# A four-layer transformer step on one core: pair weights made between attention items, keys transposed back on TensorE, and probability transposes placed between score products

### What does this kernel compute?

```
x = x + L0_xattn(ctx, layernorm(x), ...)
x = x + L0_ffn(layernorm(x), ...)            # 8 experts, top 2
x = x + L1_xattn(layernorm(x), ctx, ...)     # causal, gated
x = x + L1_ffn(layernorm(x), ...)            # 8 experts, top 2, GELU

def L0_xattn(tokens, latents):               # 16 heads of 64
    lat = layer_norm(latents, ln_l_g, ln_l_b)
    kv_in = concat([layer_norm(tokens, ln_m_g, ln_m_b), lat])   # 768 rows for each batch
    q = lat @ Wq;  k, v = split(kv_in @ Wkv)
    attn = softmax(q @ k.T / 8)              # for each head and batch, 256 x 768
    return concat_heads(attn @ v) @ Wout
```

### Which lines change?

The first item now waits only for batch 0's keys and the weights of head pair 0. The weights of pairs 1 to 7 are transposed, multiplied and split between items; the order of the first eight items becomes two heads for each batch in turn. Keys are centred and scaled on ScalarE, transposed on TensorE, multiplied by the norm's weights as per-partition columns, and the untransposed keys are got by transposing those back on TensorE. From item 8 on, a half's six transposes stand between and behind its later score products. Probability buffers have four slots instead of two, the loads of the second layer's weights are cut in halves and start at item 8, and the hardware loops are written out.

```diff
+            def pair_T(p):                  # tensor engine
+                pe.wait_ge((w_rest_loaded if p else w_first_loaded), 48)
+                if p:
+                    pe.wait_ge(q_low_ready, pair_T_item(p) + 2)
+                c = p * P
+                transpose(WT_PS[:, 0, :], wq_sb[:, c:c + P])
+                transpose(WT_PS[:, 1, :], wkv_sb[:, c:c + P])
+                transpose(WT_PS[:, 2, :], wkv_sb[:, HEADS * DH + c:HEADS * DH + c + P]).then_inc(pair_wT_made, 1)
...
+            def keys_back(b):
...
+                for i in range(KT):
+                    last = transpose(PT_PS[:, i * P:(i + 1) * P], early[:, b * NK + i * P:b * NK + (i + 1) * P])
+                last.then_inc(kv_made, 1)
...
+            def scores_and_probs_T(n, j, m, i):
+                scores_waits(n, j)
+                score_term(n, j, 0, 0, 512)
+                score_term(n, j, 0, 512, NK)
+                score_term(n, j, 1, 0, 512)
+                probs_T_waits(m, i)
+                probs_T_tile(i, 0)
+                score_term(n, j, 1, 512, NK)
+                probs_T_tile(i, 1)
+                score_term(n, j, 2, 0, 512)
+                probs_T_tile(i, 2)
+                score_term(n, j, 2, 512, NK).then_inc(scores_ready, 1)
+                for t in range(3, KT):
+                    last = probs_T_tile(i, t)
+                last.then_inc(probsT_made, 1)
...
-            with pe.Fori(1, ITEMS // 8 - 1) as p:
-                for k in range(8):
-                    item(p * 8 + k, k, p * 2)
...
+            keys_T(0, 0)
+            pair_T(0)
+            keys_T(0, 1)
+            pair_AB(0, 0)
+            pair_AB(0, 1)
+            queries(0)
+            for n in range(ITEMS):
+                if n < PAIR_ITEMS:
+                    scores(n, 0)
+                else:
+                    scores_and_probs_T(n, 0, n - 1, 1)
+                if n in keys_items:
+                    keys_T(keys_items[n], 0)
+                    keys_T(keys_items[n], 1)
+                if n in keys_back_items:
+                    keys_back(keys_back_items[n])
+                if 1 <= n < PAIR_ITEMS:
+                    probs_T(n - 1, 1)
+                if n >= 2:
+                    attend(n - 2, 1)
+                if n + 1 < ITEMS:
+                    queries(n + 1)
+                if n < PAIR_ITEMS:
+                    scores(n, 1)
+                else:
+                    scores_and_probs_T(n, 1, n, 0)
+                if n in pairs_T:
+                    pair_T(pairs_T[n])
+                if n in pairs_AB:
+                    pair_AB(pairs_AB[n], 0)
+                    pair_AB(pairs_AB[n], 1)
...
```

More of the change, by code:

```diff
@@ L257, in _ @@
[L257 to L263, removed]
+            pair_weights(0, 1, w_first_loaded)
@@ new lines, in _, with small_loads @@
+            load(sp, x_cur[:, QT:NT, :], A["x"].rearrange("b (j p) d -> p (b j) d", p=P)[:, QT:NT, :], x_loaded[1])
+            for b in range(1, B):
+                load(sp, ctx_sb[:, b, :, :], ctx_v[:, b, :, :], ctx_loaded[b])
+            sp.wait_ge(ctx_loaded[1], 16)
+            pair_weights(1, NPAIR, w_rest_loaded)
+            def small_loads():
+                for i, name in enumerate(("L0_ffn_w_gate", "L1_ffn_router_w")):
+                    load(sp, small[:, i * D:(i + 1) * D], A[name], small_loaded)
+                load(sp, b1n[:, :], A["L1_ffn_b1"].rearrange("e (t p) -> (e t) p", p=P), small_loaded)
+                for i, name in enumerate(("L1_xattn_norm_w", "L1_xattn_gate_b", "L1_ffn_ln_w", "L1_ffn_ln_b")):
+                    load(sp, rows1[:, i, :], A[name].partition_broadcast(P), rows1_loaded)
+                load(sp, rb_row[:, :], A["L1_ffn_router_b"].partition_broadcast(P), rows1_loaded)
+                load(sp, qk1w[:, 0, :], A["L1_xattn_q_w"], qk1w_loaded)
+                load(sp, qk1w[:, 1, :], A["L1_xattn_k_w"], qk1w_loaded)
+                load(sp, qk1w[:, 2, :], A["L1_xattn_gate_w"], qk1w_loaded)
@@ new lines, in _, with half_in, half_out @@
+            w_in_v = A["L0_ffn_w_in"].rearrange("e (t p) d -> p e t d", p=P)
+            def half_in(e, i):
+                t = slice(i * FT // 2, (i + 1) * FT // 2)
+                load(sp, w_in_sb[:, e, t, :], w_in_v[:, e, t, :], w_in_loaded)
+            def half_out(e, i):
+                f = slice(i * FF // 2, (i + 1) * FF // 2)
+                load(sp, w_out_sb[:, e, f], A["L0_ffn_w_out"][e][:, f], w_out_loaded)
+            sp.wait_ge(probs_ready, 2 * PAIR_ITEMS)
+            small_loads()
@@ L264, in _ @@
+            for e in range(E):
+                half_in(e, 0)
+                half_in(e, 1)
+            for e in range(E):
+                half_out(e, 0)
+                half_out(e, 1)
             for e in range(2):
@@ L269, in _ @@
                 load(sp, b2d[t * E:(t + 1) * E, t, :], A["L1_ffn_b2"], b2_loaded)
[L271 to L275, removed]
+            for e in range(2, E):
+                sp.wait_ge(expert_wT_made, 2 * e - 2)
+                load(sp, w1n[:, e % 2, :, :], w1_v[:, e, :, :], w1_loaded[e % 2])
+                load(sp, w2n[:, e % 2, :], w2_v[:, e, :], w2_loaded[e % 2])
             for c in range(2, 4):
@@ L303, in first_rsqrt @@
[L303 to L339, removed]
@@ L453, in attended_high @@
-            def attended_high(n, k):
-                act.wait_ge(attended_made, n + 1)
-                nc.scalar.copy(yh[:, k % 2, :], Y_PS).then_inc(attended_high_ready, 1)
-            def item(n, k, start=3, last=False):
-                if start >= 1:
-                    probs_T_high(n - 1, k - 1, 1)
-                exponentials(n, k, 0, start == 0)
-                if start == 0:
-                    kv_high(B - 1)
-                if start >= 2:
-                    attended_high(n - 2, k)
-                if not last:
-                    queries_high(n + 1, k + 1)
-                probs_T_high(n, k, 0)
-                exponentials(n, k, 1, start == 0)
@@ L473, in _, with probs_T_high @@
-            for k in range(8):
-                item(k, k, start=min(k, 3))
-            with act.Fori(1, ITEMS // 8 - 1) as p:
-                for k in range(8):
-                    item(p * 8 + k, k)
-            for k in range(8):
-                item(ITEMS - 8 + k, k, last=k == 7)
+                                     accum_out=den[:, 2 * (n % 8) + j, :]).then_inc(probs_ready, 1)
+            def probs_T_high(n, j):
+                act.wait_ge(probsT_made, n * 2 + (j + 1))
+                nc.scalar.copy(probs_slot(n, 0)[:, :, j * P:(j + 1) * P],
+                               PT_PS[:, 0:NK].rearrange("p (i q) -> p i q", i=KT)).then_inc(probsT_high_ready, 1)
@@ new lines, in _ @@
+            keys_T(0, 1)
+            pair_AB(0)
+            for k in range(2):
+                normalise_keys(1, k, 3)
+            queries_high(0)
+            for k in range(2):
+                normalise_keys(2, k, 4)
+            for n in range(ITEMS):
+                if n in keys_items:
+                    keys_T(keys_items[n], 0)
+                    keys_T(keys_items[n], 1)
+                if n and n in keys_back_items:
+                    keys_back_high(keys_back_items[n])
+                if n >= 1:
+                    probs_T_high(n - 1, 1)
+                exponentials(n, 0)
+                if n == 0:
+                    keys_back_high(0)
+                if n >= 2:
+                    attended_high(n - 2)
+                if n + 1 < ITEMS:
+                    queries_high(n + 1)
+                if n in pairs_T:
+                    pair_T(pairs_T[n])
+                if n in pairs_AB:
+                    pair_AB(pairs_AB[n])
+                if n == 0:
+                    keys_T(1, 0)
+                    keys_T(1, 1)
+                if n == 1:
+                    keys_back_high(1)
+                probs_T_high(n, 0)
+                exponentials(n, 1)
+                if n == 2:
+                    for k in range(2):
+                        normalise_keys(B - 1, k, B + 1)
@@ L629, in _ @@
                 expert(s, s, first=True)
-            with act.Fori(1, E // 2 - 1) as i:
-                for s in range(2):
-                    expert(i * 2 + s, s)
-            for s in range(2):
-                expert(E - 2 + s, s, last=s == 1)
+            for e in range(2, E):
+                expert(e, e % 2, last=e == E - 1)
             act.wait_ge(norm_rstd_ready, 5)
@@ L745, in queries_low, with key_stats, latents, minus_means @@
-            def queries_low(n, k):
+            def key_stats(b, split=False):
+                lat, tok = slice(b * KT + CT, (b + 1) * KT), slice(b * KT, b * KT + CT)
+                def latents():
+                    dve.wait_ge(x_loaded[min(b, 1)], 16)
+                    for j in range(QT):
+                        stats_of(x_cur[:, QT * b + j, :], b * KT + CT + j)
+                def minus_means(part):
+                    step(nc.vector.tensor_scalar(minus_mean[:, part], mv[:, part, 0], -1.0, None, ALU.mult))
```

(245 more changed lines are left out.)

459 lines of the change are left out of this document (179 added, 280 removed).

### Where does the old version spend its time?

The page is one execution under the profiler, slowest core; times in us unless marked ns, Lnnn a source line. Parts: engine busy times, 40 slices in busy tenths (PEclk is TensorE's granted clock), DMA queues, the critical chain, the costliest instruction groups (busy, mean ns, idle before and its releaser), DMA issues.

```text
span 614.0 us, 13787 instructions
## 1 busy us (share of the span) xinstructions
PE 569.4 (93%) x4917; PEld 455.9 (74%) x4917; DVE 515.4 (84%) x1191; ACT 362.9 (59%) x728; POOL 60.1 (10%) x88
## 2 busy tenths in 40 slices
PE   4567999999999999999999999999998979999994
PEld 3455888888888888888888888888855758577773
DVE  2976888888888888888888888886597877999998
ACT  1436676666766667666676666765465464356542
POOL 1682000000000000000000000000053020000002
PEclk8669999999999999999999999999989998999998
DMA  8434000000000000000000000000000010112001
GB/s 221 140 105 167 2 2 1 1 2 0 0 0 0 0 0 0 0 0 0 0 0 0 0 1 1 1 1 2 2 1 1 1 62 9 35 36 69 0 2 35
DMA packets 15539, 13.83 MB, mean 23 GB/s; under 512 B 928, under 2 KB 12048, under 8 KB 15504
## 3 DMA queue, kind: packets, MB, share of 16 engines
q1 hardware_dynamic: 11248, 11.27, 5.9%
q10 hardware_dynamic: 4256, 2.10, 1.5%
HBM read 12.84 MB, written 0.52 MB: 22 GB/s over the span
## 4 chain that ended last, share of the span: by engine, by line
PE 80%; DVE 14%; ACT 2%; DMA 2%; issue 2%; ACTq 1%; POOL 1%; DVEq 0%
PE ps L1209 20%; PE ps L1134 16%; PE ps L1231 7%; PE ps L1233 7%; PE ps L1232 7%; PE ps L1491 2%; PE ps L1493 2%; PE ps L1492 2%; PE ps L1476 2%; PE ps L1478 2%; PE ps L1477 2%; DMA ctx_sb<-in_ctx 2%; DVE kvf L721 1%; PE ps L1295 1%; PE ps L1246 1%
## 5 line engine op out<-in xcount | busy, mean ns | idle before, releaser
L443 ACT CAST pth<-ps 128x768 f16<-128x768 f32 x128 | 102.3, 799 | 120.6 <-PE ps L1134 120.6
L788 DVE TENSOR_TENSOR ptl<-ps,pth 128x768 f16<-128x768 f32 x128 | 122.5, 957 | 27.1 <-ACT pth L443 26.3
L782 DVE TENSOR_REDUCE neg_max<-ps 128x1 f32<-128x768 f32 x128 | 121.3, 948 | 0.8 <-PE ps L1209 0.2
L450 ACT ACTIVATE probs<-ps,neg_max 128x768 f32<-128x768 f32 x128 | 115.7, 904 | 3.7 <-DVE neg_max L782 2.7
L1134 PE MATMUL ps<-ident,probs 128*128 128x128 f32 x812 | 111.1, 273 | 4.1 <-ACT probs L450 2.7
L1134 PEld LDWEIGHTS ps<-ident,probs 128*128 128x128 f32 x812 | 92.6, 141 | 20.6 <-ACT probs L450 3.9
L1209 PE MATMUL ps<-kv,qkh 128*128 128x512 f16 (+1 forms) x512 | 104.7, 327 | 0.9 <-ACT qkh L425 0.6
L1233 PE MATMUL ps<-pth,kv 128*128 128x256 f16 x384 | 104.7, 273 | 0.0
L1232 PE MATMUL ps<-ptl,kv 128*128 128x256 f16 x384 | 104.7, 273 | 0.0
L1231 PE MATMUL ps<-pth,kv 128*128 128x256 f16 x384 | 104.6, 273 | 0.0
L1209 PE MATMUL ps<-kv,qkl 128*128 128x512 f16 (+1 forms) x256 | 62.9, 327 | 0.0
(11 more groups left out here) (190 smaller groups left out, 989.0 us busy)
## 6 DMA issues: line engine op xcount, KB each, us to landing
w<-in_L_ffn_w_out SPq DMA_DIRECT2D x1, 2048.0 KB, 9.8
w1n<-in_L_ffn_w SPq DMA_DIRECT2D x8, 256.0 KB, 3.4
w2n<-in_L_ffn_w SPq DMA_DIRECT2D x8, 256.0 KB, 3.6
ctx_sb<-in_ctx ACTq DMA_DIRECT2D x4, 256.0 KB, 9.7
w<-in_L_xattn_Wkv SPq DMA_DIRECT2D x1, 768.0 KB, 10.9
x_cur<-in_x ACTq DMA_DIRECT2D x1, 512.0 KB, 4.6
w<-in_L_xattn_Wq SPq DMA_DIRECT2D x1, 384.0 KB, 9.2
w<-in_L_xattn_Wout SPq DMA_DIRECT2D x1, 384.0 KB, 10.5
```

The costliest lines, as they stand in the source:

```text
L443: nc.scalar.copy(pth[:, k % 2, :, j * P:(j + 1) * P], PT_PS[:, 0:NK].rearrange("p (i q) -> p i q", i=KT)).then_inc(probsT_high_ready, 1)
L450: nc.scalar.activation(probs[:, j, :], S_PS[j][:, 0:NK], ACT.Exp, bias=neg_max[:, j:j + 1], accum_out=den[:, 2 * (k % 8) + j, :]).then_inc ...
L782: nc.vector.tensor_reduce(neg_max[:, j:j + 1], S_PS[j][:, 0:NK], op=ALU.max, axis=AX.X, negate=True).then_inc(max_ready, 1)
L788: nc.vector.tensor_tensor(ptl[:, k % 2, :, q], PT_PS[:, 0:NK].rearrange("p (i q) -> p i q", i=KT), pth[:, k % 2, :, q], ALU.subtract).then ...
```

### What were the times without the change?

| what | us |
|---|---|
| median time | 615.3 |
| profiled execution, span | 614.0 |
| TensorE busy | 569.4 (93%) |
| VectorE busy | 515.4 (84%) |
| ScalarE busy | 362.9 (59%) |
| GpSimd busy | 60.1 (10%) |
| chain that ended last: TensorE / VectorE | 80% / 14% |

### What was predicted before the run?

Bound by a chain through the context load and VectorE until the first score products, by TensorE from the steady pace on. 615.3 - 18 (start) + 11 (loop waits and pair weights) = 608 us, 8 in 10 between 594 and 626.

### What happened to the run time?

Change in run time: +7.1%.

The changed kernel takes 659.2 us (median of 3 runs, 658.76 to 659.78) against 615.3: 7.1% slower, ratio 1.0709 with a 95% interval of 1.069 to 1.0729. Its profiled execution has a span of 657.4 us against 614.0.

The account below looks back on a forecast made before the run.

Parts of the forecast that it names:

- which wait closes the loop: In the loop: first transpose, scores, drain, maximum and exponential make 3.0 us per half against 2.94; 56 items cost plus 6 to 12.
- pair weights: Inside the loop: six pairs' weights add about 1 us each, less what idle time absorbs; plus 4 us.
- strongest way to the other side: In the loop: copies ahead of maximum and exponential stretch halves to 3.2 us; loop 29 us longer, kernel about 630 us.
- early start: Before item 8: item 0's scores at 16 us instead of 42.5, item 8 near 77 instead of 95.5; minus 18 us.
- TensorE's work per half does not shrink: In the loop: six transposes go at 0.11 us each, and the last of them also takes 0.11.

Follow-up runs that it names:

- six transposes ahead: The changed kernel with all six transposes of a half together ahead of the last three score products, instead of three between them and three behind: 672.3 us, ratio 1.0916.

### Why was the prediction wrong?

**Main cause.** The kernel became 43.9 us slower (659.2 against 615.3) mainly because three score products now stand between the first and the last transpose of a half (128 query rows of an item; an item is one head and one batch), while the transposes have a single place to land in (two banks, 768 columns). That place is held until the transposes have been copied out twice: by ScalarE as the high float16 part, then by VectorE, which subtracts it to get the low part. Only then may the next half's first transpose write. This is a closed loop: 1.32 us from the first transpose until the high copy starts (0.86 before, with six transposes in a row), 0.80 high copy, 0.03 between the copies, 0.96 low copy, 0.14 to the next first transpose: 3.25 us for each of 112 half items. Before, the same loop was 0.86 + 0.80 + 0.03 + 0.96 + 0.14 = 2.79 us (the last term taken from the changed kernel), just below the 2.94 of TensorE's own work, and so did not show. The two copies in the kernel before, behind six transposes that start at 255.54:

```profile
256.40 0.80 ACT L443 CAST pth<-ps 128x768 f16<-128x768 f32 x1 [0.70 <-PE ps L1134]
...
257.23 0.96 DVE L788 TENSOR_TENSOR ptl<-ps,pth 128x768 f16<-128x768 f32 x1 [0.16 <-ACT pth L443]
```

With this placing alone, the kernel before took 650.3 us instead of 615.9; with the placing alone undone, the changed kernel took 629.4 instead of 659.2. With only the low copy cut in two, so that the next transposes may begin after its first part, the changed kernel took 643.6 us and the half fell to 3.09.

The Trainium skill, "Perfetto Trace Analysis", section "Matmuls", advises rotating independent groups of products through the PSUM banks, in which products land, so that the copies of one overlap the products of the next. No run here gave the transposes a second place, so that advice is not tested. The runs show that buffers behind the place do not replace one: a half takes 3.25 us with two buffers for the copied probabilities (the placing alone, in the kernel before) and with four (the changed kernel). The same page, section "Optimizing Scalar/DVE Operations", says that where ScalarE or VectorE is not saturated but holds another engine up, breaking up its instructions may let work be completed sooner. The trace agrees: VectorE was busy 78.1 of 100 us in the changed kernel's loop, and cutting its low copy in two gave back 15.6 us.

**Step that failed: which wait closes the loop.** The prediction said that the wait moves to maximum and exponential, and priced the path through scores, maximum and exponential at 3.0 us against 2.94: 6 to 12 us in all. That path exists, a little longer than priced: with the low copy cut in two it is the one that closes, at 3.09 us. But it is not the longest in the changed kernel. The high and low copies were counted only as load on ScalarE and VectorE; when their source may be written again was not asked, though both durations, 0.80 and 0.96, stood in the timeline of before. The term came out at about 7 us where 29.8 (placing undone) to 34.5 us (placing alone) were measured, and 35.4 where the pair weights were left out (644.8 against 609.4 us).

**The strongest way to the other side** that it named, every half stretched to 3.2 us and a kernel of about 630 us, had nearly the right pace (3.25) for another reason, copies queued ahead of maximum and exponential. It kept the pair weights at plus 4 us and the early start at minus 18.

**Pair weights inside the items: mis-sized.** Put at 4 us for six pairs, they cost 14.4 (659.2 against 644.8 us without pairs 2 to 7) and, with the transposes put back so that TensorE sets the pace, 20.0 (629.4 against 609.4). Before, this work stood between 19.7 and 43.5 us. Busy time of the kernel before in that stretch (PE, PEld, DVE, ACT, POOL, clock, DMA):

```profile
20.00:30.00 10.00, 7.72 (x48) 5.74 (x46) 9.76 (x41) 6.62 (x13) 6.72 (x9) 0.74 0.52 141
30.00:40.00 10.00, 5.77 (x36) 4.55 (x36) 9.86 (x24) 4.11 (x8) 7.76 (x8) 0.66 0.43 120
```

TensorE was busy 13.5 of 20 us and VectorE 19.6, so VectorE set the pace, and TensorE's and ScalarE's part of the weights took place beside it; what it cost there was not measured by a run. Inside the items little idle time absorbs it: 2.4 us a pair in the changed kernel, 3.3 where TensorE is full.

**The start: right in kind, a third in size.** Item 0's scores were put at 16 us and started at 15.9. But the first eight items were given 61 us and took 70.2 (15.9 to 86.1). And item 8 of the kernel before was put at 95.5 us, six items behind score products at 60.2 that were taken for an item's first; they are those of item 2's second half, and item 8 begins at 92.4. So item 8 starts 6.3 us earlier, not 18. The chain of waits of the changed kernel shows part of the reason (start, duration, engine, line):

```profile
29.66 0.86 PE ps L1141 x6
30.54 0.81 ACT kv L471
31.37 0.97 DVE kv L785
32.34 0.14 issue
32.47 1.51 PE ps L1141 x6
...
36.96 1.24 ACT early L437 x2
...
45.01 2.30 ACT early L446 x6
```

The turned-back keys land in the same two banks as the probabilities (29.66), and the next probabilities wait until both copies have read them (32.47): one more round of that place for each batch, 2.81 us in this one, with copying keys (1.24) and normalising them (2.30) on the chain besides. TensorE's clock adds to it: after a wait of 1.97 us for those copies its granted clock was 0.50 from 32.4 to 35.4 us, the lower of its two levels (1.2 GHz), and six transposes took 1.51 us (32.47) instead of 0.86 (29.66). After a wait of 2.90 us the same happened from 49.0 to 52.8 us (granted clock 0.55).

**What held.** TensorE's work per half does not shrink: a transpose between two score products takes the same 0.11 us as one in a row. And the early start does bring item 8 forward: with the transposes put back and without the weights of pairs 2 to 7, the kernel took 609.4 us, 1.1% under the kernel before (ratio 0.9889, 0.9863 to 0.9914). That kernel leaves out work that the kernel before does, so it does not show that the early start pays by itself. With those weights made and only the transposes put back, the kernel took 629.4 us, still 13.5 over the kernel before: the pair weights inside the items cost more than the early start gains.

### What carries over to other kernels?

When the order of an engine's work is changed, list every buffer that this work writes and, for each, the loop from its first write over all readers to the next first write; compare that loop with the pace of the bounding engine. Here one stood at 2.79 of 2.94 us, so whatever was placed inside it beyond 0.15 us went into the time: the three score products lengthened it by 0.46 us and the half by 0.31. Work moved from a start that another engine bounds into a loop that its own engine bounds stops being nearly free, even if it takes the same engine time: here six head pairs' weights cost 14.4 to 20.0 us.

### What had not been expected of the hardware

- Float32 transposes of 128 columns started 0.11 us apart in a row, and a transpose between float16 products took 0.11 too (251.14 to 251.25 in the changed kernel); only the first behind the wait took longer there, 0.14. No row shows a price for changing between the two kinds of product.
- From the end of a ScalarE exponential to the transpose that waited for it 0.05 us passed (six transposes ahead; low copy cut in two), from the end of a VectorE copy 0.14 (the placing alone in the kernel before). In the changed kernel the gap was 0.24 behind the exponential and 0.14 behind the low copy, while the profile named the exponential as the releaser: the size of the gap told which of two waits had ended last, and the run with the low copy cut in two bore it out.
